# The first layer's attention context stored and loaded by GpSimd's queue, and scaled and projected at the end of a step

**Trace summary.** How to read it: one execution, slowest core, us unless ns; L and a number is a source line. 1 busy time by engine, 2 the same in 40 slices (tenths; PEclk the granted TensorE clock), 3 DMA queues, 4 the chain that set the end, 5 groups by cost and what they waited for, 6 DMA issues and landing times.

```text
span 375.5 us, 6134 instructions; the slowest of 8 cores (366.4 to 375.5 us)
## 1 busy us (share of the span) xinstructions
PE 302.3 (81%) x2228; PEld 229.7 (61%) x2228; DVE 224.0 (60%) x466; ACT 171.8 (46%) x322; POOL 130.6 (35%) x223
## 2 busy tenths in 40 slices
PE   1557596338966496999999999999988989898994
PEld 0556595328966495878887888966664444443353
DVE  3457447316746755185478679669775767775023
ACT  3333254405744353044555357434234657576660
POOL 7010766004474756536356743334450000000000
PEclk9958588857988987599999999999999999999898
DMA  8658979986673959205154325992005800000001
GB/s 133 124 100 174 171 129 246 251 175 122 125 108 66 202 108 198 50 4 160 23 148 119 113 85 155 176 269 91 0 0 106 166 2 3 0 2 0 2 2 56
DMA packets 64767, 39.08 MB, mean 104 GB/s; under 512 B 41653, under 2 KB 59706, under 8 KB 64354
## 3 DMA queue, kind: packets, MB, share of 16 engines
q1 hardware_dynamic: 61186, 31.84, 39.2%
q0 software_dynamic: 1248, 3.18, 4.5%
q10 hardware_dynamic: 2304, 3.67, 3.7%
HBM read 29.32 MB, written 9.22 MB: 103 GB/s over the span
## 4 chain that ended last, share of the span: by engine, by line
PE 57%; DMA 10%; DVE 10%; SPq 9%; issue 6%; ACT 5%; ACTq 1%
PE PS L1132 31%; PE PS L1331 5%; DMA scr_qk<-piece 5%; PE PS L1294 4%; PE PS L1318 4%; SPq L562 3%; DMA piece<-scr_c 3%; DVE nmp L915 3%; SPq L532 3%; PE PS L1209 2%; DMA piece<-in_w_qkv 2%; DVE piece L743 2%; PE PS L1190 1%; ACTq L1028 1%; PE PS L1218 1%
## 5 line engine op out<-in xcount | busy, mean ns | idle before, releaser
L1132 PE MATMUL PS<-xb,piece 128*128 128x512 f32 (+1 forms) x336 | 81.6, 392 | 2.9 <-DVE xb L743 2.9
L915 DVE TENSOR_REDUCE nmp<-PS 128x1 f32<-128x512 f32 (+1 forms) x96 | 53.5, 597 | 26.1 <-PE PS L1297 23.8
L1132 PEld LDWEIGHTS PS<-xb,piece 128*128 128x128 f32 x336 | 60.1, 210 | 13.3 <-DVE xb L743 3.7
L1112 ACT ACTIVATE piece<-PS 128x1024 f32<-128x1024 f32 (+3 forms) x64 | 42.3, 705 | 19.3 <-PE PS L1321 10.9
L1132 PE MATMUL PS<-piece,piece 128*128 128x512 f32 (+1 forms) x216 | 48.6, 374 | 0.0
L1132 PEld LDWEIGHTS PS<-piece,piece 128*128 128x128 f32 x216 | 38.1, 216 | 4.8
L730 POOL TENSOR_TENSOR piece<-piece,piece 128x512 fp32r<-128x512 f32 x20 | 28.8, 1440 | 30.5 <-ACT piece L1078 30.5
L1294 PE MATMUL PS<-piece,piece 103*128 103x512 bf16 (+1 forms) x96 | 31.0, 348 | 1.8 <-DVE nmp L915 1.5
L743 DVE TENSOR_TENSOR piece<-piece,piece 128x128 fp32r<-128x128 f32 (+3 forms) x26 | 23.4, 927 | 13.6 <-ACT piece L1051 7.7
L1318 PE MATMUL PS<-piece,piece 103*128 103x512 bf16 (+3 forms) x128 | 29.6, 307 | 1.6 <-ACT piece L1084 0.9
L726 POOL TENSOR_TENSOR piece<-piece,piece 128x512 f32<-128x512 f32 x16 | 21.0, 1314 | 25.5 <-DVE piece L890 25.5
(11 more groups left out here) (152 smaller groups left out, 557.7 us busy)
## 6 DMA issues: line engine op xcount, KB each, us to landing
scr_qk<-piece SPq DMA_DIRECT2D x8, 384.0 KB, 9.4
piece<-scr_qk SPq DMA_DIRECT2D x16, 192.0 KB, 4.6
piece<-in_w_gate SPq DMA_DIRECT2D x10, 256.0 KB, 3.2
piece<-in_w_up SPq DMA_DIRECT2D x10, 256.0 KB, 3.3
piece<-in_w_down SPq DMA_DIRECT2D x10, 256.0 KB, 4.6
piece<-scr_qk SPq DMA_DIRECT2D x16, 128.0 KB, 4.6
piece<-scr_v POOLq DMA_DIRECT2D x8, 256.0 KB, 3.4
piece<-scr_cmb ACTq DMA_DIRECT2D x8, 256.0 KB, 3.7
```

Of the source, the lines that this page charges most:

```text
L915: V.tensor_reduce(nmp[:, hh, i, part:part + 1], PS[:, BANK[event], 0:a_width(i, part)], AX.X, ALU.max).then_inc(s["a_maxed"], 1)
L1112: A.activation(PT[n % 2][:, 2 * p:2 * p + 2, 0:w], PS[:, 2 * p:2 * p + 2, 0:w], ACT.Exp, scale=SCALE).then_inc(s["p_ready"], 1)
L1132: last = M.matmul(to, left(a, k), right(z, k), start=start and n == 0, stop=stop and n + 1 == len(passes))
```

**Starting point.**

- median of 3 runs: 373.58 us (373.37 to 373.83)
- profiled execution, own time: 377.27 us
- its span, slowest core (core 6): 375.5 us
- spans of the eight cores: 366.4 to 375.5 us
- TensorE busy over the span: 302.3 us, 81%
- TensorE busy, 60 to 82 us / 82 to 112 us: 9.95 of 22 us / 22.92 of 30 us
- TensorE busy, 112 to 127 us / 127 to 143 us: 11.57 of 15 us / 10.81 of 16 us
- TensorE busy, 160 to 190 us / 190 to 235 us: 29.59 of 30 us / 45.00 of 45 us
- GpSimd busy, 112 to 127 us / 127 to 143 us: 9.08 of 15 us / 10.16 of 16 us
- DMA share, 60 to 82 us / 82 to 112 us: 0.93 / 0.70
- TensorE clock granted, 60 to 82 us / 143 to 160 us: 0.72 / 0.60 of full speed

**Reference program.**

```python
xn = _layernorm(x)
qkv = (xn @ W_qkv + b_qkv).reshape(B, S, 16, 48)        # q, k, v of 16 each
scores = einsum('bshd,bsgd->bshg', q, k) / 4            # heads against heads
context = einsum('bshg,bsgd->bshd', softmax(scores), v)
attn = context @ W_out + b_out
gate = sigmoid((xn @ Wq.T) @ routers.T)                 # 255 nodes
ffn = (leaf_probs(gate) @ leaf_values) @ Wout_w.T + Wout_b
x = x + attn + ffn
# second layer: causal attention over 1,024 tokens, and a mixture of 8 experts with 2 shared ones
```

**Patch.** Three things. In `slot`, `ctx0` and `clow0` move from before the projections to right before `out0`; `negT0` moves ahead of `pv0`, and `tree0` ahead of `turn1`. The four stores of the context go from ScalarE's queue to GpSimd's. Its load goes from SyncE's queue to GpSimd's.

```diff
@@ slot(i)
     of("exp0", i - 1, True)
     order += [("norm0", 0, j) for j in tiles] * even
-    of("ctx0", i - 2)
     of("leafT0", i - 1)
     of("llow0", i - 1)
     order += [("qk0", 0, u) for u in sides] * odd
-    of("clow0", i - 2)
     if i + 1 >= TB - CH:
         of("stack0", i + 1)
     of("vg0", i + 1)
+    of("tree0", i + 1)
     of("turn1", i - 3)
     order += [("turn0", 0, j) for j in tiles] * even
+    of("negT0", i)
     of("pv0", i - 1)
     if CH <= i < TB - 2 * CH:
         of("stack0", i + CH)
     order += [("split0", 0, u) for u in sides] * odd + [("low0", 0, j) for j in tiles] * even
     of("low1", i - 3)
+    of("ctx0", i - 2)
+    of("clow0", i - 2)
     of("out0", i - 2)
     of("add0", i - 2)
-    of("negT0", i)
     of("stats1", i - 2)
-    of("tree0", i + 1)
     of("cload0", i - 1)
@@ SyncE
-                elif kind == "cload0":
-                    sp.wait_ge(c0_stored[n % 2], Q4 * 16 * (n // 2 + 1))
-                    if n >= 1:
-                        sp.wait_ge(s["cxlow_ready"], n)
-                    sp.dma_start(cS..., scr_c0[n]...).then_inc(c0_loaded[n % 2], 16)
@@ GpSimd
+                elif kind == "pv0":
+                    pool.wait_ge(s["c0_evac"], n + 1)
+                    for c in range(Q4):
+                        G.dma_start(scr_c0[n, c]..., CA0[32 * c:...]).then_inc(c0_stored[n % 2], 16)
+                elif kind == "cload0":
+                    pool.wait_ge(c0_stored[n % 2], Q4 * 16 * (n // 2 + 1))
+                    if n >= 1:
+                        pool.wait_ge(s["cxlow_ready"], n)
+                    G.dma_start(cS..., scr_c0[n]...).then_inc(c0_loaded[n % 2], 16)
@@ ScalarE, pv0
                     A.copy(CA0..., PS[...]).then_inc(s["c0_evac"], 1)
-                    act.wait_ge(s["c0_evac"], n + 1)
-                    for c in range(Q4):
-                        act.dma_start(scr_c0[n, c]..., CA0[32 * c:...]).then_inc(c0_stored[n % 2], 16)
```

More of the change, by code:

```diff
@@ L588, in _ @@
                             copy_rows(to, s["rows_copied2"])
-                elif kind == "cload0":
-                    sp.wait_ge(c0_stored[n % 2], Q4 * 16 * (n // 2 + 1))
-                    if n >= 1:
-                        sp.wait_ge(s["cxlow_ready"], n)
-                    sp.dma_start(cS.rearrange("p c q t -> p (c q) t"),
-                                 scr_c0[n].rearrange("c q d h t -> (d h) (c q) t")).then_inc(c0_loaded[n % 2], 16)
                 elif kind == "wload0":
@@ L706, in _ @@
                     grow_tree(n)
+                elif kind == "pv0":
+                    pool.wait_ge(s["c0_evac"], n + 1)
+                    for c in range(Q4):
+                        G.dma_start(scr_c0[n, c].rearrange("q d h t -> (q d) (h t)"),
+                                      CA0[32 * c:32 * c + (KD + 1) * DK // KD, :, :].rearrange("p h t -> p (h t)")).then_inc(c0_stored[n % 2], 16)
+                elif kind == "cload0":
+                    pool.wait_ge(c0_stored[n % 2], Q4 * 16 * (n // 2 + 1))
+                    if n >= 1:
+                        pool.wait_ge(s["cxlow_ready"], n)
+                    G.dma_start(cS.rearrange("p c q t -> p (c q) t"),
+                                 scr_c0[n].rearrange("c q d h t -> (d h) (c q) t")).then_inc(c0_loaded[n % 2], 16)
                 elif kind == "vload0":
@@ L1025, in _ @@
                            PS[:, BANK[event], :].rearrange("p (b h t) -> p b h t", b=Q4, h=H)).then_inc(s["c0_evac"], 1)
-                    act.wait_ge(s["c0_evac"], n + 1)
-                    for c in range(Q4):
-                        act.dma_start(scr_c0[n, c].rearrange("q d h t -> (q d) (h t)"),
-                                      CA0[32 * c:32 * c + (KD + 1) * DK // KD, :, :].rearrange("p h t -> p (h t)")).then_inc(c0_stored[n % 2], 16)
                 elif kind == "ctx0":
```

**Predicted.** Order, not work, was taken to bound the slots: about 4 us from three slots and perhaps 3 from the first, some 2 paid back by GpSimd, made 5 us less, 368.6 us, 8 times in 10 between 361.5 and 377.5.

**After the run.** The edit cost 2.8% of the run time.

The changed kernel took 383.94 us (382.23 to 386.02, median of 4 runs) against 373.48 us for the kernel before (373.16 to 373.83): a ratio of 1.028, 95% interval 1.022 to 1.0345, or 10.5 us slower.

What follows compares the result with a forecast made beforehand.

Steps and rivals of the forecast that it cites:

- ScalarE no longer stands there: ScalarE's 24.0 us in seven waits for the divided context would go, as the load is issued well before its data is wanted.
- Left ahead of the projection is a short chain: Ahead of the output projection: context copy, high part, low part, about 2.5 us; three slots gain together about 4 us.
- The change gives that load most of a slot: The divided context's load through DRAM, 8.49 us the first time, would get most of a slot before its data is wanted.
- The first slots give perhaps 3 us: In the first slots, where ScalarE and the late first load carry the chain, the change would save perhaps 3 us.
- No loss of what was gained once the experts run: Once the experts run, TensorE is full: nothing more gained there, but nothing lost.
- The strongest way to the other side: GpSimd's tree, low part, stores and load need 18 to 20 us a slot: about 380 us; slower in all 0.25.

**Why the prediction was wrong.**

The prediction was 368.6 us, 5 less than before, and 8 times in 10 between 361.5 and 377.5. The result was 383.94, 10.5 us slower than before.

**The main cause** that the runs show is where the division of the context, its high part and its low part now stand: behind the context copy of the next tile and behind VectorE's other work of the step, directly ahead of the projection that needs them. It is seen best ahead of the second tile's projection. There TensorE had waited 0.3 us before and now waited 4.9 (means over eight cores), and this step alone took 2.9 us of the 8.1 by which the mean span of the profiled executions grew. With only these two events moved ahead of the context matmuls, and queues and tree as changed, the kernel took 1.008 times the time of before (1.004 to 1.012) in place of 1.028 (1.022 to 1.0345): about 7.5 of the 10.5 us, measured on another chip. The mean over the cores' spans gives 3.0 us (375.4 over its ten timed runs, 378.5 over the four of the change). The same move made in a kernel with the tree at the end of the step, on one chip, gave 2.8 us, 391.59 to 388.77. So the runs put the place at some 3 to 7.5 us of the 10.5; the upper figure can hold a part of the collision described below, which the move also ended in two of three steps. Moved only ahead of the splitting of q and k, the events gave 1.0185 times the time (1.010 to 1.027), an interval that overlaps the change's.

**"ScalarE no longer stands there."** Right for this wait, but the wait moved on. Its wait for the divided context fell from 24.0 us in seven waits to 10.8 in three on the slowest cores (18.4 to 6.5 on the mean of eight), and VectorE's wait for the load from 15.1 to 7.9 us. But the copy of the context then waited for TensorE's context matmuls, 24.3 us in place of 6.1, and all of ScalarE's waits from 82 to 200 us together rose from 63.7 to 67.9. TensorE did not get its work earlier.

**"Left ahead of the projection is a short chain, about 2.5 us; against waits of 3.2 to 4.9 us that is 1 to 2 us for each of three slots."** This is the step that failed. The size was right where nothing was in the chain's way: TensorE stood 2.08 us in such steps. The three slots that the argument meant did lose waiting, 0.6, 0.5 and 1.1 us, half of what was forecast; the waits of 3.2 to 4.9 us had been read from the slowest core, and the mean was 2.7 to 3.8. What it left out is that the chain was not alone there. For the second tile VectorE first did 4.3 us of splitting q and k, and TensorE stood 4.9 us where it had hardly waited; for the fourth the load was late on the slowest core, and TensorE stood 3.95. Together TensorE's idle time ahead of the projection grew, from 15.7 to 20.7 us a core up to 165 us.

**"The change gives that load most of a slot."** The load was issued little earlier and then later, on the mean of eight cores: 88.8 us against 89.0 for the second tile, then 107.1 against 108.5, 122.4 against 120.1, 137.9 against 133.6. ScalarE's queue had sent the stores as soon as the context's copy ended, 1.1 us after its start. GpSimd's sent them 4.4 to 6.4 us after its start in the first six tiles, since its tree of 5.3 us stands ahead of them. For the second tile the copy itself came 7.8 us earlier (74.9 against 82.7), but the stores had landed only at 87.8 (86.1 before), so nothing of that was left for the load.

**"The first slots give perhaps 3 us."** They gave none: the first projection was added at 86.0 us against 85.6, and the next step took 2.9 us longer. The first load was issued at 72.0 us against 72.5. On the slowest core GpSimd had waited 5.1 us for the stores to land, and the load then took 11.37 us to land, while the DMA engines were filled by weights and by q and k.

**"No loss of what was gained once the experts run."** There was a further loss of 2.1 us from the sixth projection to the end of the experts, and 1.7 us in the causal attention, where the mean granted clock was 0.93 to 0.94 of full speed against 0.96. The program of that part is the same; why the clock was lower is not known.

**Not foreseen: GpSimd against VectorE.** The strongest way to the other side was named as GpSimd becoming the slot's limit, at 18 to 20 us a round and 380 us. That time came near the measured one by luck: the rounds took 15.3 to 15.8 us, and the four stores, put at up to 1.2 us each, took 2.1 us together. But GpSimd's later instructions fell on another of VectorE's: the normalization, 0.40 us before, took 3.3 to 4.7 us in 21 of 24 cases, while GpSimd issued the load and ran its 3.5 us subtraction. The Trainium skill, "SBUF — State Buffer", section "SBUF: two separate sides", says that the two engines share one pair of ports as an exclusive lock, held for a whole instruction; the trace agrees, 4.66 us for an instruction of 0.41 that ended 0.16 us after GpSimd's. What it costs was tested by leaving the subtraction out: it took the changed kernel to 1.016 and the kernel before to 0.9975. The kernel before pays for it too, on other instructions: without it TensorE's idle ahead of the projection fell there from 15.7 to 10.3 us, and in the changed kernel not at all. So at most a third of the loss is the collision's new place, and by the mean spans none of it (the two kernels are 8.1 us apart in their profiled executions with the subtraction, and 8.9 without it, or 7.9 over the timed runs without it).

**The two halves.** The new order alone, with the stores and the load on their old queues, took 1.043 times the time of before, since ScalarE's issuing of the stores, 1.8 us, then stood ahead of the high part. The new queues alone took 1.051, with 39.6 us of VectorE's waits for the load on its slowest core. Together they took 1.028.

**What stays open.** With the division ahead of the context matmuls the kernel is still slower than before, at 1.008, and VectorE waits 17.9 us a core for the load. GpSimd's tree ahead of the stores was suspected of this wait. With the tree moved to the end of the step as well, the wait was still 16.2 us, and ScalarE waited for the single buffer of the gates besides, which the tree has to read first (17.3 us on one core with the tree alone moved, and 1.039 times the time of before). A second buffer for the gates wasn't tried.

**What to carry to other kernels.**

A wait that is removed from one in-order engine is worth only what the last-ending wait of the step allows, and that has to be read for each engine's whole order: an event moved to right before its consumer also moves behind everything that each engine does in between. Read the waits on every core before you price them, and look too at the steps that have none now: the largest new wait here, 4.9 us, arose where there had been 0.3. Before a transfer goes to another queue, look at what that engine does between the data's readiness and the issue, here a 5.3 us tree where the old queue issued at once. And when GpSimd's work shifts in time, list the VectorE instructions that it will fall on, for a 0.4 us instruction can become one of 4 us.

**What the runs showed of the hardware that had not been expected.**

- Which instruction of VectorE suffers under GpSimd's 3.5 us subtraction depends on its kind. The normalization (`TENSOR_SCALAR`, SBUF to SBUF) went from 0.41 to 4.66 us, and in the kernel before the division's product (`TENSOR_TENSOR` on two SBUF inputs) from 0.42 to 3.64. A `RECIPROCAL` of 128x128 kept its 0.94 us in all 24 cases in which it lay wholly inside such a subtraction, in the kernel with the tree at the end of the step; so did subtractions with one input in PSUM, 0.42 us, that began inside one. VectorE's and GpSimd's lines of one such case:

```profile
118.67 0.94 DVE L859 RECIPROCAL piece<-piece 128x128 f32<-128x128 f32 x1
```

```profile
116.77 3.44 POOL L719 TENSOR_TENSOR piece<-piece,piece 128x1536 fp32r<-128x1536 f32 x1
```

- GpSimd's issuing of a transfer holds the normalization too. With the subtraction left out, one that began during the issue of the load took 0.98 us in place of 0.41 and ended 0.1 us behind the issue, as the lines below show; so did three more of that kernel (0.77 to 0.87 us), and eight with the subtraction in six pieces (0.69 to 1.04 us). The one that began at 125.13 us in the changed kernel, 1.0 us ahead of the subtraction and 0.1 behind the load's issue, met both in turn.

```profile
122.03 0.98 DVE L766 TENSOR_SCALAR piece<-xs,mv,rstd 128x256 f32<-128x256 f32 x1
```

```profile
121.81 1.10 POOL L710 DMA_DIRECT2D piece<-scr_c  x1 [1.01 <-DMA scr_c<-piece]
```

- Six subtractions of 0.7 us in a row held VectorE like one of 3.5 us in 11 of 24 cases (4.03 us for one normalization), and each time it came free 0.16 us behind the end of the fifth piece. Cutting GpSimd's work into pieces was no reliable way to let VectorE in.
- On GpSimd's queue four stores of 48 KB took 2.1 us to issue and the load of 192 KB 1.1 us; on ScalarE's the four took 1.5 to 4.0 us, and the load on SyncE's 0.4 us. From issue to landing the load took 4.5 us (median, core 1) against 3.3 before (core 6).
